# Attention and feed-forward kernel: probabilities transposed in half-row pieces, the second tile one step later

**Trace summary.** One profiled execution on the slowest core, in us unless ns is written; L12 is line 12 of the kernel. 1 busy time (PEld: TensorE's weight loads), 2 busy tenths in 40 slices (PEclk: granted clock), 3 DMA queues, 4 the chain that ended last, 5 costly groups with the idle time before them and its releaser, 6 DMA issues. The chain is left out here.

```text
span 3086.9 us, 63951 instructions
## 1 busy us (share of the span) xinstructions
PE 2752.6 (89%) x18436; PEld 1949.5 (63%) x18436; DVE 2228.4 (72%) x4099; ACT 1898.0 (61%) x3679; POOL 1402.6 (45%) x1055
## 2 busy tenths in 40 slices
PE   4999999999999999999999999983788889888654
PEld 3666666666666666666666666653677777777644
DVE  3767767677777777777777777662799998999521
ACT  3766767666767677676766767752456565665311
POOL 3434444343444434344443434425666766767200
PEclk9999999999999999999999999996899999999876
DMA  7131322313323133232332323203221212221399
GB/s 113 35 71 34 71 51 48 69 37 71 57 48 60 39 68 62 46 57 45 63 63 45 61 46 57 44 24 97 80 88 76 109 78 85 109 78 71 106 364 340
DMA packets 607422, 244.22 MB, mean 79 GB/s; under 512 B 448880, under 2 KB 597232, under 8 KB 599280
## 3 DMA queue, kind: packets, MB, share of 16 engines
q1 hardware_dynamic: 597104, 152.08, 23.8%
q0 software_dynamic: 4608, 58.72, 4.8%
q10 hardware_dynamic: 5376, 29.37, 2.5%
HBM read 151.99 MB, written 88.11 MB: 78 GB/s over the span
## 5 line engine op out<-in xcount | busy, mean ns | idle before, releaser
L617 DVE CUSTOM_DVE_ANT_0 neg_scores<-s_ps,mask_sb 128x750 f32<-128x750 f32 x896 | 805.5, 937 | 475.4 <-PE s_ps L425 387.7
L524 ACT ACTIVATE probs<-neg_scores,neg_max 128x750 f32<-128x750 f32 x896 | 824.4, 920 | 183.8 <-DVE neg_max L617 176.0
L533 ACT ACTIVATE probs_t<-pt_ps 125x384 f32<-125x384 f32 x1344 | 601.1, 480 | 460.4 <-PE pt_ps L434 460.1
L434 PE MATMUL pt_ps<-ident,probs 128*125 128x128 f32 x5376 | 793.0, 290 | 0.0
L434 PEld LDWEIGHTS pt_ps<-ident,probs 128*125 128x125 f32 x5376 | 654.9, 187 | 161.2 <-issue 108.4
L461 PE MATMUL o_ps<-probs_t,values 125*64 125x512 f32 (+1 forms) x3072 | 675.5, 554 | 0.5 <-DVE att L632 0.5
L367 POOL TENSOR_TENSOR att<-att,row_inv 128x512 f32<-128x512 f32 (+1 forms) x128 | 123.8, 967 | 806.1 <-DVE row_inv L643 725.4
L978 ACT ACTIVATE hid<-up_ps 128x896 f32<-128x896 f32 x256 | 235.6, 920 | 361.1 <-PE up_ps L943 339.2
L1003 DVE TENSOR_TENSOR hid_lo<-hid,hid_hi 128x896 fp32r<-128x896 f32 x256 | 415.2, 1661 | 48.6 <-ACT hid_hi L984 47.8
L425 PEld LDWEIGHTS s_ps<-k_hi,q_hi 64*128 64x128 f32 x1792 | 134.2, 185 | 285.8 <-issue 204.6
L461 PEld LDWEIGHTS o_ps<-probs_t,values 125*64 125x64 f32 x3072 | 181.1, 135 | 210.4 <-issue 155.3
(11 more groups left out here) (77 smaller groups left out, 3560.1 us busy)
## 6 DMA issues: line engine op xcount, KB each, us to landing
x_raw<-in_x_dram SPq DMA_DIRECT2D x256, 112.0 KB, 3.0
x1t_scratch<-x1t_sb SPq DMA_DIRECT2D x128, 224.0 KB, 3.1
z_in<-zt_scratch SPq DMA_DIRECT2D x28, 1024.0 KB, 16.7
out_dram<-z_out ACTq DMA_DIRECT2D x112, 256.0 KB, 6.3
values<-in_ctx_dram SPq DMA_DIRECT2D x64, 375.0 KB
keys<-in_ctx_dram SPq DMA_DIRECT2D x256, 92.0 KB
keys<-in_ctx_dram SPq DMA_DIRECT2D x256, 1.8 KB
w_raw<-in_L_ffn_up_dram SPq DMA_DIRECT2D x16, 256.0 KB, 2.7
```

The costliest lines, as they stand in the source:

```text
L434: last = pe.transpose(pt_ps[pt_bank(gg, half)][0:TT, k * P:(k + 1) * P], probs[gg][:, t * TT:(t + 1) * TT], ident[:, :])
L524: act.activation(probs[gg][:, :], neg_scores[gg][:, :], ACT.Exp, bias=neg_max[:, s:s + 1], scale=-1.0, accum_out=row_sum[:, s // (2 * NJ), ...
L533: act.activation(probs_part(j, gg, half), turned_part(gg, half), ACT.Copy).then_inc(pt_act, 1)
L617: dve.tensor_tensor_reduce(out=neg_scores[gg][:, :], in0=s_ps[gg][:, 0:T], in1=mask_sb[:, j, :], scale=-1.0, scalar=3.0e38, op0=ALU.add, o ...
```

**Old kernel.**

| what | value |
|---|---|
| time, median of 3 (lowest to highest) | 3095.47 us (3095.12 to 3096.89) |
| the profiled execution | 3088.74 us |
| its span | 3086.9 us |
| TensorE matmul busy | 2752.6 us (89%) |
| VectorE busy | 2228.4 us (72%) |
| ScalarE busy | 1898.0 us (61%) |
| mean granted TensorE clock | 0.967 |
| 60 to 2160 us (attention), 2100 us: PE, VectorE, ScalarE busy | 2011.34, 1499.57, 1419.06 us |
| exponentials (L524), 896 | 824.4 us, 920 ns each |
| mask and maximum (L617), 896 | 805.5 us, 937 ns each |
| ScalarE's copies of transposed parts (L533), 1344 | 601.1 us, 480 ns each |
| transposes (L434), 5376 | 793.0 us, 290 ns each |
| weight loads of the first score product (L425), 1792 | 134.2 us, 185 ns each (mean of one) |

**Reference program.**

```python
def _L0_xattn_ref(q, k, v, start_pos, mask):
    ...
    scores = jnp.einsum('bsgrd,btgd->bgrst', xq, xk) / math.sqrt(HEAD_DIM)
    scores = scores + mask
    probs = jax.nn.softmax(scores.astype(jnp.float32), axis=-1).astype(q.dtype)
    out = jnp.einsum('bgrst,btgd->bsgrd', probs, xv)
    return out.reshape(b, s, N_HEADS * HEAD_DIM)
...
x = x + jnp.tanh(g_xattn[0]) * _L0_xattn_ref(_layernorm(x, axis=-1), ctx_1024, ctx_1024, 0, mask_SxS2_ff0)
x = x + jnp.tanh(g_ffn[0]) * _L0_ffn_ref(_layernorm(x, axis=-1), L0_ffn_up, L0_ffn_down, L0_ffn_perm)
```

**Patch.** A transpose of 128 rows x 125 columns becomes two of 64 rows each, one for each half of the rows, written into two PSUM banks; a part is now the lower or upper 64 rows of all six key tiles instead of all rows of three key tiles. The number of elements in a part, the number of parts and the engines that copy them are the same; only that the part that VectorE copies is now the upper half of the second tile instead of the second half of the first. The second tile of a step is transposed two steps later, ahead of the scores, instead of one step later; its probabilities get two buffers, those of the first tile one. VectorE makes its copy ahead of the two masks of its step instead of behind them, and some of its smaller work is moved between or behind the masks. The shares of the weighted sum at steps 2 and 3 are one and two key tiles instead of two and one. The row sums are made ahead of the weighted sum at step 0.

```diff
--- before.py
+++ after.py
@@ -116,7 +116,8 @@
         q_hi = [sb(f"q_hi{i}", [P, QW], F32R) for i in range(2)]
         q_lo = [sb(f"q_lo{i}", [P, QW], F32R) for i in range(2)]
         neg_scores = [sb(f"neg_scores{i}", [P, T]) for i in range(2)]
-        probs = [sb(f"probs{i}", [P, T]) for i in range(2)]
+        probs_a = sb("probs_a", [P, T])
+        probs_b = [sb(f"probs_b{i}", [P, T]) for i in range(2)]
         probs_t = [[sb(f"probs_t{c}{i}", [TT, CH[c], NT, P]) for i in range(2)] for c in range(2)]
         att = sb("att", [P, NJ, P])
         x1_pair = [sb(f"x1_pair{i}", [P, NJ, P]) for i in range(2)]
@@ -214,10 +215,14 @@
         def probs_part(j, gg, half):
 
             c = int(j >= CH[0])
-            return probs_t[c][gg][:, j - c * CH[0], half * HALF:(half + 1) * HALF, :]
+            return probs_t[c][gg][:, j - c * CH[0], :, half * DH:(half + 1) * DH]
+
+        def probs_of(gg, n, j):
+
+            return probs_b[(n * NJ + j) & 1] if gg else probs_a
 
         def turned_part(gg, half):
-            return pt_ps[pt_bank(gg, half)][0:TT, 0:HALF * P].rearrange("p (t q) -> p t q", q=P)
+            return pt_ps[pt_bank(gg, half)][0:TT, 0:NT * DH].rearrange("p (t q) -> p t q", q=DH)
 
         def x_pair_of(u, n, j0, j1):
 
@@ -427,17 +432,20 @@
                             if k == 2 and c1 == T:
                                 last.then_inc(scored, 1)
 
-            def turn_probs(gg, half):
-
-                for k in range(HALF):
-                    t = half * HALF + k
-                    last = pe.transpose(pt_ps[pt_bank(gg, half)][0:TT, k * P:(k + 1) * P],
-                                        probs[gg][:, t * TT:(t + 1) * TT], ident[:, :])
-                last.then_inc(turned, 1)
+            def turn_probs(src, gg):
+
+                for t in range(NT):
+                    for half in range(2):
+                        rows = slice(half * DH, (half + 1) * DH)
+                        last = pe.transpose(pt_ps[pt_bank(gg, half)][0:TT, t * DH:(t + 1) * DH],
+                                            src[rows, t * TT:(t + 1) * TT], ident[rows, rows])
+                        if t == NT - 1:
+                            last.then_inc(turned, 1)
 
             def sum_rows(u, slot):
 
-                pe.wait_ge(pt_act, (u + 1) * (3 * NJ) - 1)
+                pe.wait_ge(expd, (u + 1) * (2 * NJ))
+                pe.wait_ge(pt_act, (u + 1) * (3 * NJ) - 3)
                 pe.sem_inc(pe_passed, 1)
                 for r in range(NR):
                     for gg in range(2):
@@ -468,40 +476,40 @@
                 here, before = exists(u, PAIRS), exists(u - 1, PAIRS)
                 for j in range(NJ):
                     m = u * NJ + j
-                    late = exists(m - 1, SLOTS)
-                    if here:
-                        scores(u, slot, j)
-
-                    if late:
-                        pe.wait_ge(expd, m * 2 - 1)
-                        await_(pe, pt_act, m * 3 - 3)
-                        turn_probs(0, 0)
-                        await_(pe, pt_dve, m - 1)
-                        turn_probs(0, 1)
-                        pe.wait_ge(expd, m * 2)
+                    if exists(m - 2, SLOTS):
+                        pe.wait_ge(expd, m * 2 - 2)
+                        pe.wait_ge(pt_act, m * 3 - 5)
                         if before and j == 1:
                             pe.wait_ge(inverted, u)
                         if next_batch(u, n) and j == 1:
                             pe.wait_ge(stat_v, batch_of(u + 1) * STEPS + 2)
                         if next_batch(u, n) and j == 3:
                             pe.wait_ge(stat_v, batch_of(u + 1) * STEPS + 7)
-                        turn_probs(1, 0)
-                        pe.wait_ge(pt_act, m * 3 - 2)
-                        turn_probs(1, 1)
-
+                        pe.sem_inc(pe_passed, 1)
+                        turn_probs(probs_of(1, n, j), 1)
+
+                    if here:
+                        scores(u, slot, j)
+
+                    if exists(m - 1, SLOTS):
+                        pe.wait_ge(expd, m * 2 - 1)
+                        await_(pe, pt_act, m * 3 - 4)
+                        await_(pe, pt_dve, m - 1)
+                        pe.sem_inc(pe_passed, 1)
+                        turn_probs(probs_of(0, n, j), 0)
+
+                    if next_batch(u, n) and j in (0, 2):
+                        pe.wait_ge(pt_act, m * 3 - 3)
+                        sum_partitions(batch_of(u + 1), j // 2, NJ, sums_ps)
+                    if before and j == 0:
+                        sum_rows(u - 1, 1 - slot)
+                        weigh(u - 1, 1 - slot, 0, (4, 5))
+                    if before and 1 <= j <= 4:
+                        weigh(u - 1, 1 - slot, 1, {1: (0, 1), 2: (2,), 3: (3, 4), 4: (5,)}[j])
                     if here and j == 5:
                         weigh(u, slot, 0, (0, 1))
                     if here and j == 6:
                         weigh(u, slot, 0, (2, 3))
-                    if before and j == 0:
-                        weigh(u - 1, 1 - slot, 0, (4, 5))
-                    if before and 1 <= j <= 4:
-                        weigh(u - 1, 1 - slot, 1, {1: (0, 1), 2: (2, 3), 3: (4,), 4: (5,)}[j])
-                    if next_batch(u, n) and j in (0, 2):
-                        pe.wait_ge(pt_act, m * 3 - 1)
-                        sum_partitions(batch_of(u + 1), j // 2, NJ, sums_ps)
-                    if before and j == 0:
-                        sum_rows(u - 1, 1 - slot)
 
             pe.wait_ge(marked, 2 * NR)
             pe.wait_ge(picked, NR + 1)
@@ -518,10 +526,10 @@
             act.wait_ge(gates_in, 32)
             act.activation(gate[:, :], gate[:, :], ACT.Tanh).then_inc(gated, 1)
 
-            def exponentials(m, gg, s):
+            def exponentials(m, gg, dst, s):
                 act.wait_ge(masked, m * 2 + gg + 1)
-                await_(act, turned, m * 4 - 2 + 2 * gg)
-                act.activation(probs[gg][:, :], neg_scores[gg][:, :], ACT.Exp, bias=neg_max[:, s:s + 1],
+                await_(act, turned, m * 4 - 2 - 2 * gg)
+                act.activation(dst[:, :], neg_scores[gg][:, :], ACT.Exp, bias=neg_max[:, s:s + 1],
                                scale=-1.0, accum_out=row_sum[:, s // (2 * NJ), gg, s % (2 * NJ) >> 1:(s % (2 * NJ) >> 1) + 1]
                                ).then_inc(expd, 1)
 
@@ -537,17 +545,14 @@
                 here = exists(u, PAIRS)
                 for j in range(NJ):
                     m = u * NJ + j
-                    late = exists(m - 1, SLOTS)
-                    behind = (u - int(j < 1), (j - 1) % NJ)
-                    if late:
-                        probs_out(*behind, 0, 0)
+                    if exists(m - 2, SLOTS):
+                        probs_out(u - int(j < 2), (j - 2) % NJ, 1, 0)
+                    if exists(m - 1, SLOTS):
+                        probs_out(u - int(j < 1), (j - 1) % NJ, 0, 0)
+                        probs_out(u - int(j < 1), (j - 1) % NJ, 0, 1)
                     if here:
-                        exponentials(m, 0, (slot * NJ + j) * 2)
-                    if late:
-                        probs_out(*behind, 1, 0)
-                        probs_out(*behind, 1, 1)
-                    if here:
-                        exponentials(m, 1, (slot * NJ + j) * 2 + 1)
+                        exponentials(m, 0, probs_of(0, n, j), (slot * NJ + j) * 2)
+                        exponentials(m, 1, probs_of(1, n, j), (slot * NJ + j) * 2 + 1)
 
             all_periods(act, period)
 
@@ -622,8 +627,8 @@
 
                 if j in (0, CH[0]):
                     await_(dve, weighed, u * 2 - 1 + int(j >= CH[0]))
-                dve.wait_ge(turned, (u * NJ + j) * 4 + 2)
-                dve.tensor_copy(probs_part(j, 0, 1), turned_part(0, 1)).then_inc(pt_dve, 1)
+                dve.wait_ge(turned, (u * NJ + j) * 4 + 4)
+                dve.tensor_copy(probs_part(j, 1, 1), turned_part(1, 1)).then_inc(pt_dve, 1)
 
             def turn_back(u, c):
                 dve.wait_ge(weighed, u * 2 + c + 1)
@@ -666,18 +671,22 @@
                 here, nxt, before = exists(u, PAIRS), exists(u + 1, PAIRS), exists(u - 1, PAIRS)
                 for j in range(NJ):
                     m = u * NJ + j
-                    late = exists(m - 1, SLOTS)
+                    if exists(m - 2, SLOTS):
+                        probs_out(u - int(j < 2), (j - 2) % NJ)
                     if here:
                         mask_and_max(m, 0, j, (slot * NJ + j) * 2)
-                        mask_and_max(m, 1, j, (slot * NJ + j) * 2 + 1)
-                    if late:
-                        probs_out(u - int(j < 1), (j - 1) % NJ)
                     if before and j == 0:
-                        turn_back(u - 1, 0)
                         invert(u - 1)
                     if next_batch(u, n) and j == 0:
                         mean_out(C // 2, sums_ps, of_next(mean, batch_of(u + 1)),
```

(10 more changed lines are left out.)

**After the run.** The edit saved 1.0% of the run time.

| | before | after |
|---|---|---|
| median (lowest to highest) | 3095.3 us (3091.62 to 3096.89, 4 runs) | 3063.63 us (3057.46 to 3070.91, 4 runs) |
| ratio | 1 | 0.990, 95% interval 0.9877 to 0.9924 |
| span of the profiled execution | 3086.9 us | 3061.3 us |
| mean granted TensorE clock | 0.967 | 0.945 |
| matmuls, instructions in all | 18436, 63951 | 23812, 75641 |

The kernel is 1.0% faster, 31.7 us by the medians. The two profiled executions differ by 25.6 us, and attention alone ends 24.4 us earlier, so nearly all of it is in attention.

A forecast was written before the change was run, and what follows sets the result against it. The prediction took TensorE to set the pace in attention, busy 2011 of 2100 us. From 3095 us it took 157 for shorter steps and added 45 for stalls behind VectorE's copy: 2983 us, range 2880 to 3100.

The forecast's parts named there:

- the transposes' pace: Attention steps on TensorE: overlapping weight loads pace twelve half-row pairs at about 1.4 us instead of 1.69, 0.3 us less per step.
- the passage between scores and transposes: TensorE changing from scores to transposes: with the same row halves, some of the 0.1 us lost there goes.
- VectorE's copy: Behind the previous step's extra work, it stalls TensorE 0.3 to 0.9 us in the longest steps; averaged 0.1 us, 45 us.
- 0.35 us, or 157 us in 448 steps: Attention steps: faster transposes and the cheaper change from scores to transposes together save 0.35 us per step, 157 us in all.
- 3095 - 157 + 45: Whole kernel: time before, less the attention steps' saving, plus stalls behind VectorE's copy, gives 2983 us.
- The other side: Attention transposes: without overlap, 24 half-row ones cost 3.4 us instead of 1.69, kernel near 3850 us; any slower result had chance 0.19.

**Why the prediction was right in its direction and wrong in its size.**

The change was forecast to take 112 us off, to 2983 us; it took 32 off, to 3064 us.

**Main cause of the small gain.** The work inside the steps became 152 us shorter (64 pairs of seven steps, 28.58 us for 30.95 each where nothing else disturbs them), and 83 us of it went at the 13 back-jumps of the batch loop, from the end of its body to its head. There TensorE now stops twice for its code, 1.1 to 1.7 us and, after five transposes, 2.2 to 3.5 us. Behind the longer pause the granted clock is at 0.50 for about 10 us, and the step after it takes 9.0 instead of 4.8 us. The cause is the position of the loop's head in the 16 KB pieces of code: the same kernel with 128 semaphore increments that nobody waits for ahead of the loop took 2976.66 us (two steps at a back-jump 11.3 us instead of 18.2), and with 256, a whole piece, 3077.07 us (17.5 us), the second pause again behind exactly five transposes. In the trace a 16 KB packet of instructions lands inside each second pause, and TensorE goes on 1.3 to 1.6 us later. The Trainium skill, page "Runtime: NRT & Kernel Launch", section "Instruction fetch mechanics", says that engines refill their code in 16 KiB blocks of 256 instructions and that a taken branch out of the window forces a fetch before execution goes on; the packets of 16 KB and the two padded runs agree with it. Where the loop's head falls is an accident of the code's length: with the 128 increments a back-jump costs 2.1 us, less than the 2.6 of the kernel before, and the time is close to the forecast 2983 us. So the miss is in part bad luck, and had the head fallen well, a forecast that left the code out would have looked right by luck.

**Right: the transposes' pace.** Pairs of half-row transposes were expected to run side by side, paced by weight loads at about 0.115 us a pair, 1.4 us a step instead of 1.69. Measured: 0.114 us a pair (0.68 us for six) and 1.37 us a step. With the passage between scores and transposes (0.35 for 0.45 us) the forecast was 0.35 us a step, 157 us in all; the undisturbed pairs show 152 us, 15 us of VectorE's hold-up already taken off. With full-row transposes in the new order the pairs went back to 31.05 us from 28.58, so this is the half rows' work and not the order's.

**Right: VectorE's copy.** That the copy, now behind the extra work of the step before, would hold up the first tile's transposes was priced at 45 us. The third and fourth pairs of a batch lose 2.2 us more than before, 33 us, and 0.24 us in nearly every pair adds about 15: about 50 us. The single hold-ups are 0.24 to 0.82 us, expected 0.3 to 0.9; in each the transposes start 0.1 us after the copy ends. With VectorE's statistics spread over other steps of the third pair the long steps moved with them and were no shorter in sum (ratio 0.970 to the kernel before against 0.963, both with 128 increments).

**The step that failed** is "0.35 us, or 157 us in 448 steps", carried into "3095 - 157 + 45": all 448 steps were priced as one step read far from the loop's edges, and nothing was put down for code, though the change doubles the number of TensorE's transposes with their weight loads. The term was missing, not mis-sized. With 83 us for the back-jumps, the measured 152, and the 33 that are not in it already, the sum is 3095 - 152 + 33 + 83 = 3059 us, near the 3064 measured.

**The other side** did not come: half-row transposes that do not overlap would have cost 3.4 us a step, and they took 1.37.

**What to carry to other kernels.**

When a change adds instructions to the engine that sets the pace, price the loop's back-jump apart from its steps: find it in the timeline, and see whether the engine stops right after the jump, or again a few instructions later in the middle of a group that waits for nothing. Where it does, idle instructions ahead of the loop shift the code and can be worth more than the change itself (here 128 of them, 87 us against 32, although they cost 7 us themselves; fewer were not tried, nor was the kernel before shifted). And judge a change of one step's work by an undisturbed pair as well as by the total, or a gain of 152 us is taken for one of 32.

**What the runs showed of the hardware.**

- The same instructions took 2977 or 3077 us, with 128 or 256 semaphore increments ahead of them.
- At the back-jumps TensorE went on 1.7 to 2.0 us after a 16 KB packet of instructions had landed, in all six traces; where five transposes later it stood again, it went on 1.3 to 1.6 us after the next packet's landing.
- Pauses of TensorE of 1.5 to 2.0 us at the back-jump left the granted clock at 1.00 in the kernel before; with 128 increments, one of thirteen pauses, of 1.76 us, was followed by 0.50 for 3.4 us. With 4.5 us of pauses around five short transposes it was at 0.50 for about 10 us, and the next step was 4.2 us longer than elsewhere, next to 4.9 in the step with the pause.
- Semaphore increments in a row are not free on TensorE: its first scores, 12 us after its last matmul in the changed kernel, came 19.15 us after it with 128 increments and 38.96 with 256: 0.15 us for each of the second 128.
- Twelve transposes of 64 rows x 125 columns over two row halves take 0.68 us, six of 128 rows 0.85 us: the same data, 20% less time.
